# Row modes stored mode-innermost instead of mode-outermost between the width and the height transform

### Which function is being tuned?

```
def _spectral_conv(h, w1, w2):
    xf = jnp.fft.rfft2(h)
    top = jnp.einsum('bixy,ioxy->boxy', xf[:, :, :M1, :M2], w1)
    bot = jnp.einsum('bixy,ioxy->boxy', xf[:, :, -M1:, :M2], w2)
    ...
    return jnp.fft.irfft2(of, s=(h.shape[-2], h.shape[-1]))
...
for l in range(LAYERS):
    sc = _spectral_conv(h, w1r[l] + 1j * w1i[l], w2r[l] + 1j * w2i[l])
    pw = jnp.einsum('bihw,oi->bohw', h, pw_w[l]) + pw_b[l][None, :, None, None]
    y = sc + pw
    ...
    h = jax.nn.gelu(y, approximate=False)
```

### What was edited?

The row modes of one partition are 32 modes (k) by 128 values (m). Before, word (k, m) lay at k * 128 + m; after, it lies at m * 32 + k. VectorE's transpose wrote words 512 bytes apart and now writes 512 neighbouring words. A weight load read 64 neighbouring words and now reads 64 words that lie 128 bytes apart. The instructions, their number, their order, their waits and the sizes of the buffers stay.

```
             xts = [x.rearrange("p (r wh c) -> p r wh c", wh=2, c=32) for x in XT]
-            x1s = [x.rearrange("p (k m) -> p k m", k=32) for x in X1S]
+            x1s = [x.rearrange("p (m k) -> p k m", k=32) for x in X1S]
             s4s = [x.rearrange("p (r m) -> p r m", r=32) for x in S4]
...
             xyb = XY[:, :].rearrange("p (m b) -> p m b", b=B)
-            x1c = [x.rearrange("p (m cb c) -> p cb c m", cb=4, c=32) for x in X1S]
+            x1c = [x.rearrange("p (cb c m) -> p cb c m", cb=4, c=32) for x in X1S]
```

### Where does the old version spend its time?

The page is one execution under the profiler, slowest core; times in us unless marked ns, Lnnn a source line. Parts: engine busy times, 40 slices in busy tenths (PEclk is TensorE's granted clock), DMA queues, the critical chain, the costliest instruction groups (busy, mean ns, idle before and its releaser), DMA issues. The chain is left out here.

```text
span 2664.8 us, 84053 instructions
## 1 busy us (share of the span) xinstructions
PE 2073.7 (78%) x33048; PEld 1332.3 (50%) x33074; DVE 1794.1 (67%) x3201; ACT 1748.0 (66%) x1973; POOL 260.2 (10%) x180
## 2 busy tenths in 40 slices
PE   2565679957779966878985888997886587888886
PEld 0233555525665534574542574552222466777775
DVE  4444458879758869847878956882000478999998
ACT  2333444457558877667876756887997347888886
POOL 0000000000000000000000000000000204444444
PEclk9777899989989988999997999999999599999999
DMA  5333469997459998567998656996544100000001
GB/s 188 146 145 144 155 236 357 362 368 254 159 223 345 363 343 274 190 253 253 362 353 296 221 215 219 363 359 222 157 148 113 19 2 1 0 0 0 0 0 24
DMA packets 198271, 521.74 MB, mean 196 GB/s; under 512 B 43548, under 2 KB 46684, under 8 KB 189916
## 3 DMA queue, kind: packets, MB, share of 16 engines
q1 hardware_dynamic: 187868, 485.63, 51.9%
q10 hardware_dynamic: 9216, 33.56, 3.3%
q0 software_dynamic: 1024, 0.27, 0.1%
HBM read 347.13 MB, written 172.23 MB: 195 GB/s over the span
## 5 line engine op out<-in xcount | busy, mean ns | idle before, releaser
L634 ACT ACTIVATE y_in<-y_in,bn_scale_shift 128x1024 f32<-128x1024 f32 x348 | 425.2, 1234 | 57.6 <-DMA y_in<-y_scratch 33.0
L675 ACT ACTIVATE row_modes<-ps,layer_params 128x1024 f32<-128x1024 f32 x256 | 284.5, 1112 | 180.8 <-PE ps L519 144.0
L427 PE MATMUL ps<-arena,c_w_forward 32*32 32x512 f32 x4096 | 201.6, 792 | 219.4 <-DVE mode_weights L814 102.9
L519 PEld LDWEIGHTS ps<-c_w_inverse,arena 64*128 64x128 f32 x4096 | 251.4, 189 | 208.9 <-issue 208.9
L513 PE MATMUL ps<-y_in,pointwise_w 64*64 64x512 f32 x2048 | 276.1, 608 | 43.9 <-DVE arena L850 18.9
L850 DVE STREAM_TRANSPOSE arena<-ps 128x512 f32<-128x512 f32 x256 | 250.6, 1052 | 81.8 <-PE ps L498 80.8
L519 PE MATMUL ps<-c_w_inverse,arena 64*128 64x128 f32 x4096 | 300.7, 287 | 0.0
L807 DVE STREAM_TRANSPOSE arena<-y_in 128x1024 f32<-128x1024 f32 x160 | 190.9, 1223 | 162.6 <-ACT y_in L621 141.2
L640 ACT ACTIVATE modes<-ps 128x512 f32 (+1 forms) x128 | 125.6, 1085 | 181.3 <-PE ps L442 172.0
L856 DVE BATCH_NORM_STATS2 bn_stats<-row_modes 128x512 f32 (+1 forms) x256 | 171.3, 669 | 108.0 <-ACT row_modes L675 105.8
L1180 POOL TENSOR_TENSOR tokens_normed<-tokens_normed,ffn_bias 128x768 f32<-128x768 f32 x120 | 219.0, 1825 | 231.0 <-DVE tokens_normed L1706 231.0
(11 more groups left out here) (198 smaller groups left out, 3572.9 us busy)
## 6 DMA issues: line engine op xcount, KB each, us to landing
y_in<-y_scratch SPq DMA_DIRECT2D x412, 512.0 KB, 5.5
mode_weights<-in_modew SPq DMA_DIRECT2D x64, 1024.0 KB, 7.4
y_scratch<-row_modes SPq DMA_DIRECT2D x256, 256.0 KB, 4.5
y_scratch<-row_modes SPq DMA_DIRECT2D x512, 128.0 KB, 4.7
mode_weights<-y_scratch SPq DMA_DIRECT2D x100, 512.0 KB, 5.0
y_scratch<-y_in ACTq DMA_DIRECT2D x64, 512.0 KB, 3.7
mode_weights<-x_parts SPq DMA_DIRECT2D x96, 72.0 KB
x_parts<-modes SPq DMA_DIRECT2D x12, 192.0 KB, 2.6
```

The source lines that it names most:

```text
L427: last = pe.matmul(ps1[cb][32 * j:32 * j + 32, :], C1[row, wh, :], xts[i][row, j * 32:j * 32 + 32, wh, n * 16:n * 16 + 16], start=(wh == 0 ...
L519: last = pe.matmul(psY[k % 2][:, at:at + 128], s4s[i][64 * hh:64 * hh + 64, k * 4 + r, :], C4[64 * hh:64 * hh + 64, :], start=False, stop= ...
L634: act.activation(chunk, chunk, ACT.Gelu, bias=SS[:, 1:2], scale=SS[:, 0:1]).then_inc(s_hc, 1)
L675: act.activation(YO[k % 4], psY[k % 2][:, :], ACT.Identity, bias=PRM[:, 2:3]).then_inc(s_ye, 1)
```

### How fast was the old version?

| quantity | before |
|---|---|
| median of three runs | 2662.46 us |
| profiled execution, its own time | 2666.52 us |
| span of the profiled execution | 2664.8 us |
| TensorE matmuls busy | 2073.7 us (78%) |
| TensorE weight loads busy | 1332.3 us (50%) |
| VectorE busy | 1794.1 us (67%) |
| ScalarE busy | 1748.0 us (66%) |
| GpSimd busy | 260.2 us (10%) |
| mean granted TensorE clock | 0.924 |

### Did it help?

The edit cost 5.6% of the run time.

The kernel is slower by 148 us: 2661.38 us before and 2809.83 us after (medians of four runs each, after 2808.37 to 2814.28), a ratio of 1.0557 with a 95% interval of 1.0531 to 1.0584. The profiles count the same number of instructions on every engine.

The account below looks back on a forecast made before the run. Before the change VectorE was taken to bound layers 1 to 3, after it TensorE. 2662 us plus 94 (84 plus perhaps 25, less some 15) gave about 2755; forecast 2750 us, range 2600 to 2880.

Parts of the forecast that it names:

- What was said of VectorE: Forward transform, layers 1 to 3: VectorE bounds it; changed transposes fall from 1.02 to about 0.6 us, a half needs 7.0.
- the other outcome: Forward transform: strided loads stay hidden behind matmuls, VectorE's gain comes through, kernel ends near 2607 us; chance of faster 0.37.
- the price of a load: Height transform: each of 128 strided weight loads a half doubles from 30 to 60 ns.
- The half was to take 10.0 us: Forward transform, layers 1 to 3: 7.7 us of heights with the widths make 10.0 us a half on TensorE.
- The term of 84 us for layers 1 to 3: Forward transforms, layers 1 to 3: TensorE sets the pace, adding 2 us by 42 halves, 84 us.
- the ends and layer 0 add perhaps 25: Serial ends of the layers and layer 0: slower loads add perhaps 25 us.
- some 15 were taken back for the faster transposes: Where VectorE's transposes stand alone: their faster writes give back some 15 us.
- Loads would have stayed hidden: Height transform, layers 1 to 3: heights under 5.4 us a half leave TensorE below today's pace.

### Why the direction was right and the size too small

The main cause of the 148 us: TensorE's f32 weight loads for the height transform, 64 words a partition, take 62 ns each when the words lie 128 bytes apart and 30 ns when they are neighbours. The forward transform of each of the four layers goes through the images in eight quarters of two halves each, and one half has 128 such loads. In a half TensorE does a width and a height transform (the loads belong to the height transform), while VectorE transposes four chunks of images and, as the changed step, the four results of the width transform. With the strided read alone, VectorE's writes left as before, the kernel took 2829.15 us against 2659.53 beside it.

What was said of VectorE held in the main. It bounded layer 1 before the change, busy for 40.00 us of 40; in the stretch of layer 2 that was read it was busy for 72.86 of 76.26 us. Its transpose was to fall from 1.02 us, the mean over the kernel, to about 0.6 us; four in a row fell from 3.68 to 2.46 us, 0.62 each. The prediction had also priced the other outcome, that the strided loads stay hidden and only VectorE's gain shows: 2607 us, some 55 us less than before. With the neighbouring writes alone, and the loads reading neighbouring words, the kernel took 2623.79 us: 36 us less by the medians and 48 by the profiled spans. A half took 7.19 us where I had 7.0, because VectorE then waits for ScalarE, and the forward transform of layer 0 went only from 274.2 to 269.4 us, because a lower granted clock of TensorE there took back most of what the transposes saved: in the half read, 1.1 us of 1.1.

What was said of the price of a load held too, but by luck as much as by argument. A load was to double to 60 ns; it took 62. No row showed a strided weight load, the nearest strided read gave 83 ns, and the doubling was taken by analogy from VectorE's scattered writes; only the runs make it a measured fact. The half was to take 10.0 us; the one shown takes 10.31 (7.96 of loads and 2.35 of widths).
The term of 84 us for layers 1 to 3 came out close, again with luck. It was 42 halves of 2 us. From the start of one width transform to that of the next, 39 of these halves took 323.1 us before and 406.3 after, 83.2 more. Two errors stand against each other in it. A half after the change takes 10.3 us, not 10.0. And a half before did not always take 8.05: in layers 2 and 3 it took 8.4 on average, at a granted clock of 0.89 in the stretch of layer 2 that was read, where TensorE waited 2.6 to 3.3 us for VectorE in every second half. In the changed kernel TensorE never waits there and the granted clock is 1.00. So part of the loss came back as clock, and layers 2 and 3 lost 33 us each where layer 1 lost 37.

The step that failed in size is "the ends and layer 0 add perhaps 25", from which some 15 were taken back for the faster transposes, a net of 10 us with no row or sum of its own. Measured, this term is 58 us. The forward transform of layer 0 lost 38.8 us (274.2 to 313.0), net of the faster transposes. The first two halves of layers 1 to 3, which have no height transform in them, became 6.6 us shorter together, and the last stretches, from the last width transform to the mode products, 25.9 us longer. Some 7 us of the 58 are the last half of each layer, which the prediction had among its 42.

In layer 0 little of the loads' growth was hidden, and the half shown says why. Before, a block of 32 loads took 1.01 us and ran beside ScalarE's write-out of a chunk, 1.11 us; TensorE's next projection waited some 0.3 us for ScalarE. That wait was nearly all the room there was. A block grew to about 2.05 us, so that ScalarE waits for TensorE instead. Four blocks grew by 4.2 us, of which some 0.8 was absorbed by the waits; the widths, at a lower granted clock, took 0.3 longer; four faster transposes gave 1.1 back; and the half grew by 2.61 us, from 17.05 to 19.66.

Three numbers of the prediction do not fit its own rows, and none changes this account. Its sum is 2756 us and it forecast 2750. Loads would have stayed hidden with heights under 8.05 - 2.34 = 5.7 us a half, not 5.4. And VectorE's 4.57 and 3.68 us add up to 8.25, because the two records overlap.

Three other causes fell. The loads do not collide with VectorE's new writes: they take 62 ns with the old writes, and also where VectorE is idle. Nor is the power of two to blame: at 124 bytes a load still takes 59 ns. Nor is TensorE's clock: over the whole kernel it was granted 0.924 of full speed before and 0.933 after.

### What carries over to other kernels?

A layout that is passed from one engine to another has a price on both sides, and it need not be all of one or all of the other: with the modes in pairs, runs of 8 bytes gave VectorE its full writing rate and TensorE nearly its full loading rate (31 ns a load against 30), and the kernel went from 2662.27 to 2622.22 us where the change had gone to 2809.83. Before a bounding engine is relieved, read how much slack the engine on the other side has; here it was 8.05 - 2.34 - 3.95 = 1.8 us a half, and the loads grew by 4.15. And where several engines wait for one another in turn, idle time is not slack: in the first layer TensorE waited some 6 us in every half between its loads and the next width transform, and yet only some 0.8 of the 4.2 us that its loads grew was absorbed.

### What did the runs show of the hardware that was not expected?

The cost of a spread-out load is a step and not a slope: 30 ns at 4 bytes, 31 at 8, 61 at 16, 59 at 124, 62 at 128. The small difference between 124 and 128 bytes was not expected either and is not explained.

The price of a spread-out load did not move with TensorE's clock. In the first layer of the changed kernel a block of 32 loads took 2.04 us in a stretch with a granted clock of 0.51 (the lower level, 1.2 GHz) and 2.07 us at 1.00 (2.4 GHz). Neighbouring words, with the change made on the writing side only, took 1.79 us at 0.51 and 1.01 us at 1.00:

```profile
143.30:145.40 2.10, 2.10 (x38) 2.04 (x32) 0.00 (x0) 0.00 (x0) 0.00 (x0) 0.51 0.03 8
145.97:148.05 2.08, 2.08 (x33) 2.07 (x32) 0.67 (x1) 1.12 (x1) 0.00 (x0) 1.00 0.00 0
```

```profile
219.56:221.36 1.80, 1.80 (x37) 1.79 (x32) 0.00 (x0) 0.00 (x0) 0.00 (x0) 0.51 0.00 0
221.96:223.00 1.04, 1.04 (x33) 1.01 (x32) 0.00 (x0) 0.77 (x1) 0.00 (x0) 1.00 0.00 0
```

VectorE's transpose out of PSUM wrote runs of 8, 16 and 2048 bytes at the same rate, 2.46 to 2.47 us for four of 512 words, and single words 512 bytes apart took 3.68 to 3.86 us. It read its PSUM source with a stride of 64 bytes in all of them, and with runs of 8 bytes and more it still took 0.62 us for 512 words.
